# A transformer layer on one core: the maxima's rows by SyncE's queue, high parts by one bitwise operation, expert weights packed and half of them loaded early

## The diff under test

1. The high part of q and k is taken by one bitwise AND with -4096 instead of from a product with 4097 and two subtractions. ScalarE's second copy goes away.
2. ScalarE still copies the turned maxima. SyncE issues their two stores into the query rows, at a fixed place between the loads of keys and values.
3. The host packs w1, w3 and w2 of each expert, already turned, as 128 partitions x 768 numbers. 32 of the 64 are kept on the chip and are loaded when the last unit's attention is done, over the memory of the keys and probabilities; each of the others is loaded when the slot it replaces has been used.
4. TensorE turns the slots only. Turned slots, hidden activations and outputs have two buffers each in the accumulators' memory, the weighted results four. The 256 slots of an expert are laid out with two neighbouring rows per partition. The loops over experts are unrolled.

```diff
@@ project, ScalarE and VectorE
                     nc.scalar.activation(whole[:, m], banks[m][:], ACT.Copy, scale=scale).then_inc(whole_done, 1)
-                    nc.scalar.activation(lifted[:, m], banks[m][:], ACT.Copy, scale=LIFT * scale).then_inc(lifted_done, 1)
...
-                    wait(dve, lifted_done, n + 1)
-                    nc.vector.tensor_tensor(upper[:, m], lifted[:, m], whole[:, m], ALU.subtract).then_inc(upper_done, 1)
-                    wait(dve, upper_done, n + 1)
+                    wait(dve, whole_done, n + 1)
                     wait(dve, qk_stored[m], 16 * b)
-                    nc.vector.tensor_tensor(parts[:, m, 0], lifted[:, m], upper[:, m], ALU.subtract).then_inc(high_done, 1)
+                    nc.vector.tensor_scalar(parts[:, m, 0].bitcast(I32), whole[:, m].bitcast(I32), HIGH_BITS, None,
+                                            ALU.bitwise_and).then_inc(high_done, 1)
@@ attend_and_route, SyncE
+            def keep_top(u):
+                at = u % QUERIES_KEPT
+                taken_by_act(sp, ("top", u))
+                for a in range(2):
+                    sp.dma_start(q_to[a * HALF + TOP_ROW:a * HALF + ROWS, at],
+                                 top_out[:].rearrange("p (a q) -> p a q", a=1).broadcast_to([MAX_ROWS, 2, QB])
+                                 ).then_inc(top_kept, 16)
...
                 for r in range(n_chunks(u)):
+                    last = r == n_chunks(u) - 1 and u + 1 < UNITS
+                    apart = n_chunks(u) <= 4
+                    if last and not apart:
+                        keep_top(u + 1)
                     if u + 2 < UNITS and r < n_chunks(u + 2):
                         load_keys(u + 2, r)
+                    if last and apart:
+                        keep_top(u + 1)
...
             load_x(NB - 1)
+            sp.wait_ge(pair_filled, place["turned", UNITS - 1])
+            sp.wait_ge(pv_done, steps_before[UNITS])
+            for e in range(W_KEPT):
+                sp.dma_start(weights[:, e], w_packed[e]).then_inc(w_in[e], 16)
@@ attend_and_route, ScalarE (keep_top becomes copy_top)
-                act.wait_ge(q_in[at], 16 * Q_LOADS * (u // QUERIES_KEPT + 1))
...
-                for a in range(2):
-                    act.dma_start(queries[a * HALF + TOP_ROW:a * HALF + ROWS, at].bitcast(F32),
...
@@ experts, SyncE
+            for e in range(LOADS):
+                sp.dma_start(slot_n[:, e], slot_rows[e]).then_inc(slots_in[e], 16)
+            for e in range(E):
+                if e + LOADS < E:
+                    sp.wait_ge(turned, e + 1)
+                    sp.wait_ge(weighted, CC * (e + 1))
+                    sp.wait_ge(added[e % NACC], added_before(e) + 16 * CC)
+                    sp.dma_start(slot_n[:, e % LOADS], slot_rows[e + LOADS]).then_inc(slots_in[e % LOADS], 16)
+                if e + W_KEPT < E:
+                    sp.wait_ge(out_ready, e + 1)
+                    sp.dma_start(weights[:, e % W_KEPT], w_packed[e + W_KEPT]).then_inc(w_in[e % W_KEPT], 16)
@@ experts, TensorE: the turning of w1, w3 and w2 is gone
-                        nc.tensor.transpose(pair[0][:, 0, (k * DC + c) * FE:(k * DC + c + 1) * FE],
-                                            w13_n[:, n, k, c * P:(c + 1) * P], ident[:])
...
-                    last = nc.tensor.transpose(pair[0][:, 1, c * P:(c + 1) * P], w2_n[:, n, c, :], ident[:])
@@ experts, ScalarE
+    ye = sb(scope, "ye", [P, 4, CC, D])
...
+            def weigh(e):
+                act.wait_ge(out_ready, e + 1)
+                if e >= 4:
+                    act.wait_ge(added[e % NACC], added_before(e - 2))
@@ experts, GpSimd
+            for e in range(E):
+                a = e % NACC
+                if e >= NACC:
+                    pool.wait_ge(added[a], added_before(e))
                 for s in range(CC):
+                    pool.wait_ge(weighted, CC * e + s + 1)
                     nc.gpsimd.indirect_dma_start(
```

More of the change, by code:

```diff
@@ L57 @@
 ROWS = TOP_ROW + MAX_ROWS
-LIFT = 4097.0
 HIGH_BITS = -4096
@@ L78 @@
 LOADS = 8
+W_KEPT = 32
+W_ROW = 3 * D
 def alibi_slopes():
@@ L301, with build @@
 PROBS = 4
-def build(nc, x, w_qkv, w_out, gate_w, e_bias, w1, w2, w3, s_gate, s_up, s_down,
+def build(nc, x, w_qkv, w_out, gate_w, e_bias, w_packed, s_gate, s_up, s_down,
           c_q_rows, c_k_rows, c_ident, c_masks, c_eye, c_before, c_tri, c_slot, c_ids, c_spare,
@@ L333, in build @@
         ident = sb(kernel_scope, "ident", [P, P])
+        with ExitStack() as before_weights:
+            keys = sb(before_weights, "keys", [P, 2, 2, T], F32R)
+            probs = sb(before_weights, "probs", [P, PROBS, HJ, QB])
+        weights = sb(kernel_scope, "weights", [P, W_KEPT, W_ROW])
+        w_in = [sem(kernel_scope, f"w_in{n}") for n in range(W_KEPT)]
         with ExitStack() as layer_scope:
@@ L344, in build @@
                                  c_tri, c_slot, c_ids, c_spare, qk_d, v_d, slots_d, acc_d,
-                                 pair, ring, mix, ident, g_t, sg_t, su_t, sd_t)
+                                 pair, ring, mix, ident, g_t, sg_t, su_t, sd_t, keys, probs, weights, w_in, w_packed)
         with ExitStack() as scope:
-            experts(nc, scope, sb, sem, w1, w2, w3, slots_d, acc_d, pair, single, ident)
+            experts(nc, scope, sb, sem, w_packed, w_in, slots_d, acc_d, pair, ring, ident, weights)
         with ExitStack() as scope:
@@ L382, in project @@
     whole = sb(scope, "whole", [P, MC, QB])
-    lifted = sb(scope, "lifted", [P, MC, QB])
-    upper = sb(scope, "upper", [P, MC, QB])
     parts = sb(scope, "parts", [P, MC, PARTS, QB])
@@ L404, in project @@
     whole_done = sem(scope, "whole_done")
-    lifted_done = sem(scope, "lifted_done")
-    upper_done = sem(scope, "upper_done")
     high_done = sem(scope, "high_done")
@@ L516, in body @@
                 for m in range(MC):
-                    wait(pe, lifted_done, MC * (b - 1) + m + 1)
+                    wait(pe, whole_done, MC * (b - 1) + m + 1)
                     for c in range(DC):
@@ L611, in attend_and_route @@
 def attend_and_route(nc, scope, sb, sem, x, w_out, e_bias, q_rows_d, k_rows_d, c_masks, c_eye, c_before, c_tri,
-                     c_slot, c_ids, c_spare, qk_d, v_d, slots_d, acc_d, pair, ring, mix, ident, g_t, sg_t, su_t, sd_t):
-    keys = sb(scope, "keys", [P, 2, 2, T], F32R)
+                     c_slot, c_ids, c_spare, qk_d, v_d, slots_d, acc_d, pair, ring, mix, ident, g_t, sg_t, su_t, sd_t,
+                     keys, probs, weights, w_in, w_packed):
     queries = sb(scope, "queries", [P, QUERIES_KEPT, 2, QB], F32R)
@@ L617, in attend_and_route @@
     vals = sb(scope, "vals", [P, V_KEPT, TB, HJ * VW])
-    probs = sb(scope, "probs", [P, PROBS, HJ, QB])
     maxima = sb(scope, "maxima", [P, TB, HJ, NB])
@@ L860, in _ @@
             load_queries(3)
+            keep_top(0)
             todo = [(u, r) for u in range(UNITS) for r in range(n_chunks(u))]
@@ L1093, in exps, with copy_top @@
                                      pair_of(("scores", u, i, l))[:, :, 0:n], ACT.Exp).then_inc(pair_taken, 1)
-            def keep_top(u):
-                at = u % QUERIES_KEPT
-                act.wait_ge(q_in[at], 16 * Q_LOADS * (u // QUERIES_KEPT + 1))
+            def copy_top(u):
                 if u:
@@ L1102, in keep_top @@
                 nc.scalar.copy(top_out[:], one_bank(("top", u))[0:MAX_ROWS]).then_inc(pair_taken, 1)
-                taken_by_act(act, ("top", u))
-                for a in range(2):
-                    act.dma_start(queries[a * HALF + TOP_ROW:a * HALF + ROWS, at].bitcast(F32),
-                                  top_out[:].rearrange("p (a q) -> p a q", a=1).broadcast_to([MAX_ROWS, 2, QB])
-                                  ).then_inc(top_kept, 16)
             def take_mix(u):
@@ L1144, in take @@
                     nc.scalar.copy(base[:, 2 * n:2 * n + 2, :].rearrange("p n d -> p (n d)"), misc).then_inc(pair_taken, 1)
-            keep_top(0)
+            copy_top(0)
             for u in range(UNITS):
@@ L1150, in _ @@
                         if extra[0] == "top":
-                            keep_top(extra[1])
+                            copy_top(extra[1])
                         elif extra[0] == "turned":
@@ L1183, in _ @@
                 pool.wait_ge(pair_filled, 4 * (e + 1))
-                pool.dma_start(slots_d.rearrange("(e c p) w -> e p c w", c=CC, p=P)[e], empty[:]).then_inc(filled, 16)
+                pool.dma_start(slots_d.rearrange("(e p c) w -> e p c w", c=CC, p=P)[e], empty[:]).then_inc(filled, 16)
             stores = E
@@ L1487, in _, with experts @@
                 route(tick, NB - 1)
[L1490 to L1494, removed]
+def experts(nc, scope, sb, sem, w_packed, w_in, slots_d, acc_d, pair, ring, ident, weights):
     slot_n = sb(scope, "slot_n", [P, LOADS, CC, PAY])
-    w13_t = sb(scope, "w13_t", [P, 2, 2, DC, FE])
-    w2_t = sb(scope, "w2_t", [P, W2_KEPT, D])
     slot_t = sb(scope, "slot_t", [P, 2, DC, CAP])
```

(166 more changed lines are left out.)

## What the kernel has to compute

```python
x = x + attention(layernorm(x)) @ W_out      # exact softmax, ALiBi bias -slope*|j-i|, keys j >= i only
y = layernorm(x)
idx, w = route(y @ gate.T)                   # sigmoid, bias, best 4 of 8 groups, best 8 experts, w normalized * 2.5
xe[e, pos] = y[token]                        # first 256 tokens of each expert, later ones dropped
h  = silu(einsum('ech,efh->ecf', xe, w1)) * einsum('ech,efh->ecf', xe, w3)
ye = einsum('ecf,ehf->ech', h, w2)           # w1, w3: 128 x 256, w2: 256 x 128 per expert
out = x + segment_sum(ye * w, token) + silu(y @ s_gate.T) * (y @ s_up.T) @ s_down.T
```

## Baseline

| | |
|---|---|
| Median of 3 runs | 2512.02 us (2503.47 to 2519.84) |
| Profiled execution, its own time | 2513.28 us |
| Span | 2511.5 us |
| TensorE matmul busy | 2184.2 us (87%) |
| VectorE busy | 1734.5 us (69%) |
| ScalarE busy | 1314.3 us (52%) |
| GpSimd busy | 613.5 us (24%) |
| DMA moved | 264.21 MB, mean 105 GB/s |

### Its profile

One profiled execution on the slowest core, in us unless ns is written; L12 is line 12 of the kernel. 1 busy time (PEld: TensorE's weight loads), 2 busy tenths in 40 slices (PEclk: granted clock), 3 DMA queues, 4 the chain that ended last, 5 costly groups with the idle time before them and its releaser, 6 DMA issues. The chain is left out here.

```text
span 2511.5 us, 39776 instructions
## 1 busy us (share of the span) xinstructions
PE 2184.2 (87%) x14238; PEld 1136.3 (45%) x14238; DVE 1734.5 (69%) x3484; ACT 1314.3 (52%) x1736; POOL 613.5 (24%) x579
## 2 busy tenths in 40 slices
PE   7848999999999999999999999999989883588881
PEld 4514344344444444444444444444445553477671
DVE  6958988887888888887887787776757444233232
ACT  3301766676666666666666666665555341233330
POOL 3500111112000031000500050041050617466662
PEclk9955999998999999999999999999989786799995
DMA  5782444444212242222322232232122200699997
GB/s 197 278 164 72 120 129 128 122 139 144 70 54 60 57 133 74 58 60 63 86 66 55 56 89 62 57 83 54 51 69 52 61 21 14 156 211 206 206 205 226
DMA packets 248628, 264.21 MB, mean 105 GB/s; under 512 B 39610, under 2 KB 189796, under 8 KB 248360
## 3 DMA queue, kind: packets, MB, share of 16 engines
q1 hardware_dynamic: 206952, 200.25, 28.6%
q0 software_dynamic: 38288, 54.87, 9.6%
q10 hardware_dynamic: 3216, 6.82, 1.1%
HBM read 174.98 MB, written 119.47 MB: 117 GB/s over the span
## 5 line engine op out<-in xcount | busy, mean ns | idle before, releaser
L1236 DVE TENSOR_REDUCE maxima<-ring 128x1 f32<-128x512 f32 (+3 forms) x2176 | 1282.1, 638 | 369.6 <-PE ring L904 186.1
L1092 ACT ACTIVATE probs<-pair 128x1024 f32<-128x1024 f32 (+3 forms) x1152 | 1041.7, 953 | 380.5 <-PE pair L928 274.7
L899 PE MATMUL ring<-keys,queries 50*128 50x512 f32 (+3 forms) x2176 | 773.3, 464 | 49.6 <-DVE maxima L1236 22.8
L899 PEld LDWEIGHTS ring<-keys,queries 50*128 50x128 f32 x2176 | 323.8, 189 | 654.3 <-DVE maxima L1236 500.7
L952 PE MATMUL mix<-probs,vals 128*32 128x512 f32 (+3 forms) x4608 | 585.6, 581 | 2.7 <-ACT mixed L1113 2.7
L928 PE MATMUL pair<-queries,keys 58*128 58x512 f32 (+3 forms) x2304 | 556.5, 428 | 34.1 <-ACT probs L1092 13.3
L928 PEld LDWEIGHTS pair<-queries,keys 58*128 58x128 f32 x2304 | 288.1, 190 | 127.2 <-issue 33.8
L1225 POOL DMA_INDIRECT slots<-rows,index x256 | 251.6, 983 | 156.2 <-DVE index L1439 79.5
L1211 POOL TENSOR_TENSOR total_in<-total,chosen 128x64 f32<-128x64 f32 x8 | 2.8, 352 | 983.7 <-DVE chosen L1402 983.7
L1683 POOL DMA_INDIRECT acc<-ye,slot_n x128 | 197.3, 1541 | 124.6 <-ACT ye L1627 91.8
L952 PEld LDWEIGHTS mix<-probs,vals 128*32 128x32 f32 x4608 | 91.4, 109 | 131.4 <-issue 106.8
(11 more groups left out here) (162 smaller groups left out, 1767.0 us busy)
## 6 DMA issues: line engine op xcount, KB each, us to landing
keys<-qk_parts SPq DMA_DIRECT2D x864, 64.0 KB, 2.4
vals<-v_padded SPq DMA_DIRECT2D x144, 256.0 KB, 2.9
w_n<-in_L_ffn_w SPq DMA_DIRECT2D x192, 128.0 KB, 3.7
slots<-empty POOLq DMA_DIRECT2D x64, 324.0 KB, 3.3
slot_n<-slots SPq DMA_DIRECT2D x64, 324.0 KB, 5.0
qk_parts<-parts SPq DMA_DIRECT2D x32, 512.0 KB, 2.8
queries<-qk_parts SPq DMA_DIRECT2D x192, 64.0 KB
v_padded<-vpad SPq DMA_DIRECT2D x8, 1024.0 KB, 5.8
```

Source lines behind the costliest of these rows:

```text
L899: last = nc.tensor.matmul(into[:, 0:QB - hidden], queries[rows, u % QUERIES_KEPT, l, n * P:(n + 1) * P], keys[rows, u % 2, l, key_slot(u, ...
L1092: nc.scalar.activation(probs[:, i % PROBS, 2 * l:2 * l + 2, 0:n], pair_of(("scores", u, i, l))[:, :, 0:n], ACT.Exp).then_inc(pair_taken, 1)
L1236: nc.vector.tensor_reduce(maxima[:, n, j:j + 1, r], tile_bank(v, t)[:, 0:QB - hidden], AX.X, ALU.max).then_inc(tiles_maxed, 1)
```

## On the chip

Change in run time: -3.0%.

The kernel after takes 2436.89 us (median of 4 runs, 2433.5 to 2445.74), against 2515.66 us for the kernel before in the same comparison (2503.47 to 2519.84). The ratio is 0.970, with a 95% interval from 0.9655 to 0.9745. The profiled execution has a span of 2436.8 us.

What follows compares the result with a forecast made beforehand. Full DMA engines were taken to bound the expert stage, VectorE then TensorE the projection, TensorE the attention stage. The sum was 2512 - 45 (experts) - 4 (their start) - 13 (projection) = 2450 us, between 2415 and 2480.

Steps and rivals of the forecast that it cites:

- the term of the projection: Projection: VectorE loses 22.5 us of work, TensorE binds next; about 10 us won, with 3 us in the tail.
- The attention stage: Attention stage: TensorE is busy 1729 of 1820 us, so the forecast change is 0 us, give or take 8.
- the expert stage: Expert stage, first to last accumulating store start: about 250 us for 295, 45 us less.
- moving 64 issues from ScalarE to SyncE touches little: Attention stage: moving the issues touches little of TensorE's 1729 busy us; 0 us, give or take 8.
- SyncE's queue as a new wait: Attention stage: maxima queue behind key and value loads, 3 us stall per unit; about 2590 us. Slower by over 1%: 0.02.
- 4.1 us per expert: Expert stage, first 32 experts: full DMA traffic remains, but in longer pieces; 4.1 us per expert.
- 3.75: Expert stage, second half, without weights coming in beside the slots: 3.75 us per expert.
- ten of 22 TensorE instructions per expert: Expert stage: the change was said to take out ten of 22 TensorE instructions per expert, 41.6 + 26.1 us.
- The stage's start: Start of the expert stage: first slots no longer queue behind weights; some 4 us won.

## Looking back

### Why the time was forecast well and two of its terms wrongly

The kernel went from 2515.66 to 2436.89 us, 79 us less; 2450 was forecast, from a sum of 62 us. The direction and the range from 2415 to 2480 held, and so did the term of the projection. Two others did not. The attention stage was put at nothing and won 25 us; the expert stage was put at 45 us and won 32. The errors have opposite signs, and 13 of the 25 us were hidden by the other: that part of the close figure is luck.

**The causes, by undoing each.** The largest is that ScalarE no longer issues the maxima's stores: with them back on its queue the kernel took 2465.46 us, 28.6 more. Second is the early loading: with all weights loaded inside the expert stage, 2459.08 us, 22.2 more. Third is the bitwise operation: with the product, ScalarE's second copy and two subtractions back, 2449.30 us, 12.4 more. With two result buffers instead of four the expert stage took 8 us more. The removed turning of weights (six products per expert added: 1.3 us more) and the slots' layout (1.2 us more) are within the spread. These come to 74 of the 79 us, or to 61 if each is held against the kernel before of its own comparison. Not tried apart were the doubled buffers of turned slots and outputs, the packing of the weights, and the copies of turned weights that ScalarE and VectorE lost.

**The step that failed** is that "moving 64 issues from ScalarE to SyncE touches little", 0 us give or take 8, because TensorE is busy 95% of the attention stage. The stage lost 25 us, from 1829.5 to 1804.3 between its first and last value products, and with the issues back on ScalarE it took 1835.4. One issue is 0.70 us on ScalarE, two stand between the copy of the maxima and ScalarE's next work, and that came 1.5 to 2.5 us after the copy in each of 32 units. ScalarE is idle over a third of the stage, but right there TensorE waits for it to free one of the two buffers that scores are formed in: 13.3 us over the stage for the products and 25.3 us for their weight loads, of which nothing and 6.2 us are left afterwards. In the units that ran at full clock in both traces 0.8 of the 1.45 us were lost, and 32 times 0.8 is the stage's 25 us. The single units of the sum are less even than that: where the granted clock differs between the traces, a unit takes up to 3.7 us more or 6.8 us less. The busy share hid the loss twice: ScalarE's issues are not counted as busy, and a 95% busy TensorE still has 90 us of gaps in 1820. The Trainium skill, "DMA: Bandwidth & Descriptors", section "Issuing engines are not separate DMA queues", says that a second issuing engine saves only the sequencer's time, "which is usually small relative to the DMA itself". The trace agrees in that part of the issue time was saved, 0.8 of 1.45 us per unit, and no more; small as that is, 25 us hung on it, since it stood in the chain.

**SyncE's queue as a new wait** was the forecast's way to a slower kernel, 2590 us: the maxima's stores stand there in order behind loads of keys and values. It did not come up. The stores were issued within 0.05 us of the copy's end in 28 of 32 units and 1.0 to 2.4 us after it in four, and TensorE's list of waits has none for their landing.

**The expert stage** was forecast to fall from 295 to 250 us and fell to 262.7, so its term was 13 us too large. The mechanism was right: half of the weights leave a stage whose DMA engines are 95% busy and come in some 35 us at 384 GB/s, in a stretch where DMA was idle. The pace was forecast as 4.1 us per expert while weights still come in, and is 4.39; then as 3.75, and is 3.88. The first was taken too low, as the same bytes were expected sooner in longer pieces. With all weights loaded inside the stage, so at equal bytes per expert, everything else in the change together brought 4.65 down only to 4.4, and undoing the larger slot pieces alone cost 1.5 us of stage. The forecast also counted ten of 22 TensorE instructions per expert as removed; its 41.6 and 26.1 us belong to six of 22, and putting six products back left the stage within 5 us. The stage's start won 5.6 us, where 4 were forecast; with the weights loaded inside the stage 3.3 of them were lost again.

**The projection** was forecast at 13 us, 10 in its body and 3 behind its last product, and won 12.6: 8.1 in the body and 4.5 behind it. In a stretch of 60 us VectorE's busy time fell from 57 to 41 us, but TensorE filled up from 54.5 to 60 and capped the gain, as the forecast said it would. Three readings behind the forecast were a little off, without changing it: the DMA engines are busy 94 to 96% of each 60 us of the expert stage and not up to 97%, VectorE is busy 91% of 20 to 120 us and 96% only from 40 us on, and TensorE 72.8 and not 73.4 of the 80 us from 40 to 120.

### What to carry to other kernels

Read what stands between two pieces of work on the engine that feeds the bottleneck, not that engine's busy share: two issues of 0.7 us ahead of an exponential cost 0.8 us each time, in 32 units. Compare stretches that ran at the same granted clock, as single ones differ by up to 6.8 us otherwise. A DMA-bound stage is helped by moving its loads into a stretch where DMA is idle; less work for an engine that waits for those loads (here six products per expert) bought next to nothing (1.3 us).

### What the runs showed of the hardware

A subtraction of 128x512 on VectorE and one on GpSimd slow each other. Before, most of the second subtractions ran beside GpSimd's: in the block that starts below, three of the four took 1.64 us, and the one that ran alone 0.69. GpSimd's took 1.65 us beside one of VectorE's and 1.27 without. VectorE's and then GpSimd's timeline of the kernel before:

```profile
55.68 0.69 DVE L601 TENSOR_TENSOR parts<-lifted,upper 128x512 f32<-128x512 f32 x1
56.29 0.68 DVE L598 TENSOR_TENSOR upper<-lifted,whole 128x512 f32<-128x512 f32 x1
57.01 1.65 DVE L601 TENSOR_TENSOR parts<-lifted,upper 128x512 f32<-128x512 f32 x1
...
50.10 1.27 POOL L483 TENSOR_TENSOR parts<-whole,parts 128x512 f32<-128x512 f32 x1 [0.63 <-DVE parts L601]
56.45 1.65 POOL L483 TENSOR_TENSOR parts<-whole,parts 128x512 f32<-128x512 f32 x1 [5.08 <-DVE parts L601]
```

VectorE's subtraction that had started first, at 56.29, kept its 0.68 us beside GpSimd's; the one that started during GpSimd's, at 57.01, took 1.65.

The bitwise operation, minimum, median and maximum in ns, after:

```profile
L600 DVE TENSOR_SCALAR parts<-whole x32: 418/427/1240, 27.5 to 111.4; 128x512 int32<-128x512 int32 x32
```

Its median of 427 ns for 512 columns stands against 681 ns for the first subtraction of the same shape, so replacing two operations with one saved more than the count of operations says: VectorE's time on the high parts fell from 66.5 to 21.0 us. The Trainium skill, "SBUF — State Buffer", section "SBUF: two separate sides", describes the port pair shared by VectorE and GpSimd as a lock held for a whole instruction, which makes the other engine wait. The durations of 0.69 alone and 1.64 us side by side, and the full speed of the one that started first, agree with that; no run here took GpSimd's part away.
